# Squares and high parts of an image chunk moved ahead, and the first two chunks interleaved, in a convolution and attention kernel on eight cores

### What does this kernel compute?

```python
def unfold(x):                      # 3x3 patches: (b, 32*9, 64*64)
    xp = jnp.pad(x, ((0, 0), (0, 0), (1, 1), (1, 1)))
    patches = jnp.stack([xp[:, :, i:i + H, j:j + W] for i in range(K) for j in range(K)], axis=2)
    return patches.reshape(x.shape[0], C * K * K, H * W)

def emha(x, wr, br, wqkv, we, be):
    xr = jnp.einsum('bdn,ed->ben', x, wr) + br[None, :, None]
    t = xr.transpose(0, 2, 1)
    q, k, v = jnp.split(t @ wqkv.T, 3, axis=-1)
    ...                             # 8 heads of 18, four spans of 1024 tokens
    attn = jax.nn.softmax(jnp.einsum('bhsnd,bhsmd->bhsnm', q, k) * SCALE, axis=-1)
    o = jnp.einsum('bhsnm,bhsmd->bhsnd', attn, v)
    ...
    return jnp.einsum('ben,fe->bfn', o, we) + be[None, :, None]

t = x
for wr, br, wqkv, we, be in three layers:
    cols = unfold(t)
    cols_n = layernorm_cols(cols, ln_g, ln_b)     # mean and deviation over the 288 patch values
    cols = emha(cols_n, wr, br, wqkv, we, be) + cols
    t = fold(cols)                                # sums the overlapping patches back
return x + jax.nn.elu(conv3x3(t, conv_w, conv_b))
```

### What was edited?

The image loads, squares, high parts, sums and low parts of a chunk get slots of their own (`image_slots`); for most chunks the squares go into slots 10, 11 and 15 and the high parts into 22, 24 and 25 of the chunk before. The first slots' chunks 0 and 1 are interleaved, chunk 1's sums and the low parts of chunks 0 and 1 go from GpSimd to VectorE, and chunk 2's statistics and products go in between the products for the maxima. A step's maxima are turned one slot later where the fourth slot of the step ahead is slot 1 of a chunk.

```diff
 CHUNK_SPAN = 32
+
+
+def image_slots(g):
+
+    if g == LEAD or g % CHUNKS == 0:
+        return -5, (0, 1, 2), (3, 4, 5), 0, 3
+    if g % CHUNKS == 1:
+        return -15, (-13, -9, -8), (-2, 0, 1), -4, 3
+    return -28, (-22, -21, -17), (-10, -8, -7), -4, 3
+
+
+def at_slots(which):
+
+    return {BEGIN[g] + q: (g, k) for g in BEGIN for k, q in enumerate(which(*image_slots(g)))}
+
+
+IMAGE_LOAD = at_slots(lambda load, squares, highs, sums, lows: (load,))
+SQUARES = at_slots(lambda load, squares, highs, sums, lows: squares)
+HIGHS = at_slots(lambda load, squares, highs, sums, lows: highs)
+SUMS = at_slots(lambda load, squares, highs, sums, lows: (sums,))
+LOWS = at_slots(lambda load, squares, highs, sums, lows: (lows,))
 VALUE_SLOTS = (6, 7)
...
         return 1
-    return 4 if any(q in (17, 25) for _, q in active((n - 1) * KT + 3)) else 3
+    return 4 if any(q in (1, 17, 25) for _, q in active((n - 1) * KT + 3)) else 3
 
...
 
+        def image_low_parts(eng, g):
+
+            ch = Chain(eng, image_low, 3 * g)
+            for k in range(3):
+                eng.wait_ge(image_high, 3 * g + k + 1)
+                rows, low = (slice(0, P), 2 * k + 1) if k < 2 else (slice(C, 2 * C), 2 * k)
+                ch.link(eng.tensor_tensor(flat_rows(x_split[rows, g % 2, low, :]), block(g, k, rows=rows),
+                                          flat_rows(x_split[rows, g % 2, 2 * k, :]), ALU.subtract))
+
         def low_part(eng, g, t):
...
             store_part(1, 2)
-            for n in range(1, AHEAD + 1):
+            for n in range(1, RING):
                 load_qk(n)
             for t in range(3):
                 store_part(2, t)
-            for n in range(AHEAD + 1, RING):
-                load_qk(n)
 
...
                         store_new(p)
-                for g, at in BEGIN.items():
-                    if slot == at - 5:
-                        load_image(g)
+                if slot in IMAGE_LOAD:
+                    load_image(IMAGE_LOAD[slot][0])
                 for g, q in active(slot):
...
 
-            def rest_and_values(g):
+            def rest(g):
                 qkv_rest(g)
                 turn_rstd(g)
-                if g + 1 < LEAD and g:
-                    stats(g + 1, pro_stat)
+
+            def all_values(g):
                 for j in (2, 3, 0, 1):
                     v_tokens(g, j)
-
-
 
...
             stats(1, pro_stat)
-            rest_and_values(0)
+            rest(0)
 
             pe.wait_ge(wprep_out, 2)
             queries_keys(1)
             spread_rstd(1, pro_rstd)
-            rest_and_values(1)
-            queries_keys(2)
-            spread_rstd(2, pro_rstd)
+            all_values(0)
+            rest(1)
+            all_values(1)
             pe.wait_ge(identb_made, 1)
...
                     if (n, i) == (0, 2):
-                        qkv_rest(2)
-                        turn_rstd(2)
+                        stats(2, pro_rstd)
+                    if (n, i) == (0, 3):
+                        queries_keys(2, (0,))
+                    if (n, i) == (0, 5):
+                        spread_rstd(2, pro_rstd)
+                    if (n, i) == (0, 6):
+                        queries_keys(2, (1,))
+                    if (n, i) == (1, 0):
+                        rest(2)
                     if n == 1 and i == 3:
...
                     take_weights(0, 2)
-                    square_mean(0, pro_stat)
-                    log_std(0)
-                    guess_std(0)
-
+
+            def chunk_std(g, bank):
+                square_mean(g, bank)
+                log_std(g)
+                guess_std(g)
+
+            chunk_std(0, pro_stat)
             act.wait_ge(wprep_out, 2)
-            for g in range(LEAD):
-                take_rstd(g, pro_rstd)
-                high_part(g, 0)
-                high_part(g, 1)
-                if g == 1:
-                    for k in range(3):
-                        image_high_part(2, k)
-                take_rtok(g)
-                middle_part(g, 0)
-                middle_part(g, 1)
-                high_part(g, 2)
-                middle_part(g, 2)
-                if g == 0:
-                    for k in range(3):
-                        square(2, k)
-                if g + 1 < LEAD:
-                    square_mean(g + 1, pro_stat)
-                    log_std(g + 1)
-                    guess_std(g + 1)
-                    take_v(g, 1)
-                    take_v(g, 0)
+            take_rstd(0, pro_rstd)
+            high_part(0, 0)
+            high_part(0, 1)
+            chunk_std(1, pro_stat)
+            middle_part(0, 0)
+            middle_part(0, 1)
+            take_rtok(0)
+            high_part(0, 2)
+            middle_part(0, 2)
+            take_rstd(1, pro_rstd)
+            high_part(1, 0)
+            high_part(1, 1)
+            middle_part(1, 0)
+            middle_part(1, 1)
+            for k in range(3):
+                square(2, k)
+            take_v(0, 1)
+            take_v(0, 0)
+            for k in range(3):
+                image_high_part(2, k)
+            take_rtok(1)
+            high_part(1, 2)
+            middle_part(1, 2)
+            take_v(1, 1)
+            take_v(1, 0)
+            chunk_std(2, pro_rstd)
+            take_rstd(2, pro_rstd)
+            high_part(2, 0)
+            high_part(2, 1)
+            middle_part(2, 0)
+            middle_part(2, 1)
+            take_rtok(2)
+            high_part(2, 2)
+            middle_part(2, 2)
             store_c(0)
...
                         take_weights(u + 1, tap)
+                if slot in SQUARES:
+                    square(*SQUARES[slot])
+                if slot in HIGHS:
+                    image_high_part(*HIGHS[slot])
                 if slot - 1 in VALUE_SLOTS:
                     take_v(LEAD - 1, 1 - VALUE_SLOTS.index(slot - 1))
                 for g, q in active(slot):
-                    if q < 3:
-                        square(g, q)
-                    elif q < 6:
-                        image_high_part(g, q - 3)
                     if q == 6:
...
             chunk_sums(dve, 0)
+            image_low_parts(dve, 0)
             take_low_weights(0, 2)
             take_biases(0)
             for s in range(STD_STEPS):
                 inverse_std(0, s, pro_stat)
+            chunk_sums(dve, 1)
             dve.wait_ge(spread_in, 16)
             dve.tensor_copy(identb[:, :], ident[:, :]).then_inc(identb_made, 1)
-            for g in range(LEAD - 1):
-                scale(g, 0)
-                scale(g, 1)
-                residue(g, 0)
-                residue(g, 1)
-                scale(g, 2)
-                if g:
-
-                    dve.wait_ge(l_done, 3)
-                    low_part(dve, g, 0)
-                    low_part(dve, g, 1)
-                residue(g, 2)
-                if g:
-                    low_part(dve, g, 2)
-                for s in range(STD_STEPS):
-                    inverse_std(g + 1, s, pro_stat)
-            scale(2, 0)
-            scale(2, 1)
+            scale(0, 0)
+            scale(0, 1)
+            image_low_parts(dve, 1)
+            inverse_std(1, 0, pro_stat)
+            residue(0, 0)
+            inverse_std(1, 1, pro_stat)
+            residue(0, 1)
+            inverse_std(1, 2, pro_stat)
+            inverse_std(1, 3, pro_stat)
+            low_part(dve, 0, 0)
+            low_part(dve, 0, 1)
+            scale(0, 2)
+            residue(0, 2)
+            scale(1, 0)
+            scale(1, 1)
+            low_part(dve, 0, 2)
+            for t in range(2):
+                residue(1, t)
+            for t in range(2):
+                low_part(dve, 1, t)
+            scale(1, 2)
+            residue(1, 2)
+            low_part(dve, 1, 2)
             for n in range(AHEAD):
                 for i in range(KT):
                     for half in range(2):
                         row_max(n, i, half)
 
-                    if (n, i) == (0, 1):
+                    if (n, i) == (0, 3):
+                        inverse_std(2, 0, pro_rstd)
+                    if (n, i) == (0, 4):
+                        for s in range(1, STD_STEPS):
+                            inverse_std(2, s, pro_rstd)
+                    if (n, i) == (0, 6):
+                        scale(2, 0)
+                    if (n, i) == (0, 7):
+                        scale(2, 1)
                         residue(2, 0)
+                    if (n, i) == (1, 0):
                         residue(2, 1)
-                    if (n, i) == (0, 2):
+                    if (n, i) == (1, 1):
                         scale(2, 2)
-                    if (n, i) == (0, 3):
+                    if (n, i) == (1, 2):
                         residue(2, 2)
...
             shift_products(0)
-            image_low_parts(0)
-            pool.wait_ge(pre_step, STD_STEPS)
-            chunk_sums(pool, 1)
-            image_low_parts(1)
-            for t in range(3):
-                low_part(pool, 0, t)
```

(19 more changed lines are left out.)

### Where does the old version spend its time?

The page is one execution under the profiler, slowest core; times in us unless marked ns, Lnnn a source line. Parts: engine busy times, 40 slices in busy tenths (PEclk is TensorE's granted clock), DMA queues, the critical chain, the costliest instruction groups (busy, mean ns, idle before and its releaser), DMA issues.

```text
span 1633.8 us, 68666 instructions; the slowest of 8 cores (1624.3 to 1633.8 us)
## 1 busy us (share of the span) xinstructions
PE 1553.2 (95%) x29673; PEld 977.2 (60%) x29673; DVE 1257.6 (77%) x2502; ACT 1086.2 (66%) x2118; POOL 431.5 (26%) x512
## 2 busy tenths in 40 slices
PE   5799999999999999999999999999999999999798
PEld 3546665666566666666566566666656656665265
DVE  4698887888688788788887787887888887884243
ACT  3366776786577777687776676786778776776110
POOL 4421221232324223231332332232223152410000
PEclk9789998999999999999999999999999999999899
DMA  4322123233332233122243342142122244224220
GB/s 136 118 76 60 55 72 109 70 106 93 111 109 87 67 111 102 57 81 63 63 132 82 97 137 82 52 133 81 60 64 83 71 128 126 73 66 84 68 63 6
DMA packets 111716, 140.29 MB, mean 86 GB/s; under 512 B 41750, under 2 KB 73102, under 8 KB 111285
## 3 DMA queue, kind: packets, MB, share of 16 engines
q1 hardware_dynamic: 108469, 134.77, 28.4%
q10 hardware_dynamic: 2944, 1.13, 0.3%
HBM read 102.00 MB, written 33.05 MB: 83 GB/s over the span
## 4 chain that ended last, share of the span: by engine, by line
PE 76%; DVE 11%; DMA 4%; ACT 3%; issue 2%; SPq 2%; POOL 1%; ACTq 1%; POOLq 0%; DVEq 0%
PE score L1039 18%; PE wsum L1053 16%; PE two L1030 16%; DVE mxs L1630 8%; PE aux L975 6%; PE aux L998 5%; PE aux L1019 4%; PE score L1242 3%; DMA Q<-cT 2%; ACT Pt L1364 2%; PE aux L944 1%; PE aux L985 1%; ACTq L1370 1%; DVE cparts L1647 1%; DMA t_pad<-tnew 1%
## 5 line engine op out<-in xcount | busy, mean ns | idle before, releaser
L1630 DVE TENSOR_REDUCE mxs<-two 128x1 f32<-128x512 f32 x1536 | 1015.9, 683 | 230.8 <-PE two L1030 225.3
L1364 ACT ACTIVATE Pt<-score 128x512 f32<-128x512 f32 x1536 | 891.7, 597 | 334.6 <-PE score L1039 317.2
L1039 PE MATMUL score<-Q,K 111*32 111x512 bf16 x6144 | 621.3, 385 | 29.4 <-ACT Pt L1364 17.1
L1030 PE MATMUL two<-K,Q 108*32 108x512 bf16 x6144 | 623.8, 387 | 7.6 <-DVE mxs L1630 6.9
L1053 PE MATMUL wsum<-Pt,Vh 128*32 128x128 f32 x12288 | 587.6, 273 | 0.1
L1053 PEld LDWEIGHTS wsum<-Pt,Vh 128*32 128x32 f32 x12288 | 389.8, 110 | 200.4 <-issue 15.3
L1039 PEld LDWEIGHTS score<-Q,K 111*32 111x32 bf16 x6144 | 174.3, 95 | 195.5 <-ACT Pt L1364 126.1
L1030 PEld LDWEIGHTS two<-K,Q 108*32 108x32 bf16 x6144 | 175.8, 95 | 42.7 <-DVE mxs L1630 32.2
L1922 POOL CAST parts<-resid 128x512 bf16<-128x512 f32 (+1 forms) x63 | 31.8, 505 | 412.7 <-DVE resid L1623 412.7
L1888 POOL COPY Vh<-Vall 128x144 f32<-128x144 f32 x96 | 29.4, 307 | 387.3 <-PE wsum L1053 354.6
L975 PE MATMUL aux<-x_split,w_split 128*128 128x512 f32 (+1 forms) x322 | 112.5, 448 | 1.2 <-POOL x_split L1865 1.2
(11 more groups left out here) (186 smaller groups left out, 1050.0 us busy)
## 6 DMA issues: line engine op xcount, KB each, us to landing
qkp<-parts SPq DMA_DIRECT2D x48, 384.0 KB, 2.9
Q<-qkp SPq DMA_DIRECT2D x96, 108.0 KB
K<-qkp SPq DMA_DIRECT2D x96, 108.0 KB
o_pad<-On SPq DMA_DIRECT2D x384, 20.6 KB
blocks<-t_pad SPq DMA_DIRECT2D x112, 65.8 KB, 2.4
blocks<-t_pad SPq DMA_DIRECT2D x54, 131.5 KB, 2.8
Q<-qkp SPq DMA_DIRECT2D x96, 72.0 KB
K<-qkp SPq DMA_DIRECT2D x96, 72.0 KB
```

The costliest lines, as they stand in the source:

```text
L1030: last = mm(maxima_bank(e)[32 * j:32 * j + 32, :], Q6[0:PROD, b, i * P + 32 * j:i * P + 32 * j + 32], K6[0:PROD, b, half * BANK:(half + 1) ...
L1039: last = mm(score[half][32 * j:32 * j + 32, :], K6[:, b, i * P + 32 * j:i * P + 32 * j + 32], Q6[:, b, half * BANK:(half + 1) * BANK], sta ...
L1364: act.activation(Pt[:, i % 4, half * BANK:(half + 1) * BANK], score[half][:, :], ACT.Exp, scale=SCALE).then_inc(exp_done, 1)
L1630: dve.tensor_reduce(mxs[:, n % 2, half, i:i + 1], maxima_bank(e), AX_X, ALU.max).then_inc(max_done, 1)
```

### How fast was the old version?

| | before |
|---|---|
| time, median of 3 runs | 1636.54 us (1634.13 to 1706.9) |
| profiled execution | 1635.6 us; span 1633.8 us on its slowest core |
| busy, share of the span | PE 95%, DVE 77%, ACT 66%, POOL 26% |
| PE busy in 40 to 60, 60 to 80, 80 to 100 us | 15.04, 16.52, 19.15 us of 20, at granted clocks 0.79, 0.67, 0.68 |
| PE busy in 140 to 200, 200 to 400, 400 to 600 us | 59.05, 195.06, 194.03 us |
| PE busy in 600 to 1000 and 1000 to 1400 us | 391.39 and 390.43 us of 400, at granted clock 1.00 |
| first score product of the slots | at 90.8 us; the last at 1503.3 us, 768 slots |

### What was expected?

TensorE was taken to set the pace in the repeated slots, with a different limit at the start. From 1636.5 us, 9 us in the slots and 3 us net at the start came off: 1624 us, range 1609 to 1637.

### What happened to the run time?

The kernel now needs 0.82% more time.

The changed kernel takes 1649.62 us (median of 4 runs) against 1635.34 us before: a ratio of 1.0082, 95% interval 1.0057 to 1.0107, so it is slower by some 13 us. The profiled execution took 1651.3 us, with a span of 1649.5 us on its slowest core.

A forecast was written before the change was run, and what follows sets the result against it.

The forecast's parts named there:

- removes most of these waits: Repeated slots: squares and high parts under full-array products remove most TensorE waits for exponentials (17.1 us) and maxima (6.9 us).
- The size of the gain in the slots: Repeated slots: 9 us counted of TensorE's 17.1 us waiting for exponentials and 6.9 us for maxima.
- The later turn: Repeated slots: turning the maxima later takes a little off TensorE's 6.9 us of waits for the maxima on VectorE.
- the 12 us of the sum: Whole kernel: the forecast gains taken off 1636.5 us, 9 us in the slots and 3 us net at the start.
- The start: Before the first score product: sums and low parts on VectorE and interleaving bring maxima's products 7 us earlier, net 3 us.
- 4 us given back: Start: chunk 2's 5.2 us of products fall among the maxima, with its deviation and scaling on VectorE, costing 4 us.
- The way to a slower kernel: First phase stalls 10 us, maxima's transfer late 1.5 us over 21 chunks, no gain: about 1675 us; over 2% slower 0.04.

### Why was the prediction wrong?

The prediction was 1624 us, with a range of 1609 to 1637 us; the time is 1649.62 us, slower than before.

**The step that failed** is that moving the squares and high parts of a chunk under the slots with full-array products "removes most of these waits". It took for granted that the image blocks are in SBUF when ScalarE comes to the square, and gave their load no term. In four chunks they were not: in the changed kernel chunks 2 and 4 of the second and third layers load their image in the very slot in which SyncE issues the seven or eight loads of a fold, behind them. The first square waited 5.79, 4.91, 5.74 and 3.67 us for the blocks, the exponentials stood behind it on ScalarE, TensorE idled 13.8 us in the four stretches of 20 us, and in them its clock was granted at 0.83, 0.83, 0.83 and 0.91. This is the main cause of the measured outcome: with the image load issued ahead of the fold's loads, and nothing else changed, the kernel took 1631.52 us instead of 1649.62 us (ratio to the kernel before 0.9959 instead of 1.0082, so some 20 us), and with the load left late but the squares of those chunks five slots later, 1627.47 us (0.9947, some 22 us). With the loads, squares, high parts, sums and low parts of all chunks back in their old slots and the rest of the change kept it took 1638.7 us, against 1636.93 us for the kernel before in the same session.

The profile before had the sign of it. At the first chunk of the second layer its chain of work, on its slowest core, reads (start and length in us; line 694 is a fold's last load, tnew the fold's result on its way to DRAM, line 465 the image load):

```profile
425.08 0.57 SPq L694
425.69 6.99 DMA t_pad<-tnew
432.69 0.03 SPq L559
432.75 0.62 SPq L465
433.41 2.48 DMA blocks<-t_pad
435.91 0.02 ACT late_img L1401
```

and ScalarE's timeline ends that wait with

```profile
435.91 0.63 ACT L1401 ACTIVATE late_img<-blocks 128x512 f32<-128x512 f32 x1 [6.06 <-DMA blocks<-t_pad]
```

There the image load waited for a fold's store to land, a dependency and not an order of issue, but with the same effect: a square that stood for 6.06 us with exponentials behind it. A change that moves loads and squares of many chunks has to be read against the fold's slots; the prediction does not name them. This wait at the second layer's first chunk is still there: 4.0 to 6.0 us on the eight cores of the kernels with the load first and with the later squares, 1.4 to 4.5 us with the old slots. It was not pursued.

**The size of the gain in the slots**, 9 us, was about right once the collision is out. By the ratios the kernel with the load first is 8 us faster than the one with the old slots (1638.7 us), and the one with the later squares 10 us, each give or take some 4 us. The waits of TensorE for exponentials fell from 17.5 us with the old slots to 10.4 and 10.3 us. In the changed kernel 24.7 us of them stand, but 13.7 us are the four collisions; the 11.0 us that are left show that the move did elsewhere what was forecast. The later turn was to take a little off the waits for the maxima: they were 6.4 and 6.9 us on two cores before and are 5.7 to 7.2 us in these three kernels, so nothing of it shows. Of the 12 us of the sum, the whole change without the collision gives 7 to 9 us against the kernel before.

**The start** was forecast as 7 us earlier for the maxima's products, 4 us given back, 3 us net. Counted from the first weight product, as the median of the eight cores, those products came 50.2 us later before and 44.3 us in the changed kernel, 5.9 us earlier; in its three variants, with the same start, 42.7 to 43.0 us. The phase from there to the first score product grew from 23.1 to 27.1 us, which is the 4 us given back. From the first weight product to the first score product it is 73.0 us before, 71.5 us in the changed kernel and 69.8 to 70.2 us in the variants: a net of 1.5 to 3.2 us. So this term held in the traces, but the time does not show it: the kernel with only the start and the turn changed has a ratio of 1.001 (0.9992 to 1.0027), and what takes the gain back is not shown. The trace shows one thing that the 7 us left out, in ScalarE's timeline of the changed kernel:

```profile
53.65 0.72 ACT L1377 ACTIVATE parts<-qn,cq 128x512 bf16<-128x512 f32 x1 [4.52 <-DMA qkp<-parts]
```

Chunks 0 and 1 use one buffer for their parts. Interleaved, chunk 1's first high part came so early that on core 3 it had to wait 4.52 us for the store of chunk 0's parts, which took 7.21 us to land; on the other cores it waited 1.0 to 3.0 us. What this wait costs was not tried.

**The way to a slower kernel** was named with two mechanisms that did not act as told: VectorE stalling the first phase of the maxima by 10 us, and the later turn making their transfer late by 1.5 us in 21 chunks. (With none of the gain these terms add up to 1678 us, not to the 1675 us that the prediction gives.) The first phase grew by the 4 us of the sum and not by 10, and TensorE's waits for the transfer are 6.9 us in the changed kernel and 7.5 to 12.0 us in its variants, against 8.2 us before: at most 4 us more, not 31.5.

The Trainium skill, DMA: Bandwidth & Descriptors, Rules for kernel authors, says to issue a transfer early and to wait on its semaphore late. The runs agree on the late wait (with the squares five slots later, 1627.47 us), and show that the slot in which an issue is written is not yet when it happens: the load was written 23 slots earlier than before, and what counted was what stood ahead of it on SyncE.

### What carries over to other kernels?

Work that is moved earlier on an in-order engine puts its inputs on the path of everything behind it: for each moved operation look up when its input lands, which transfers are issued ahead of that load in program order, and what else waits behind the operation. Where a new slot falls on the slot of a bulk transfer, issue the small, urgent load first, or let the consumer come some slots later; here the one was worth some 20 us, the other some 22 us. A wait of the same operation for the same load in the trace before, even a single one, is the sign to look for.

### What did the runs show of the hardware?

The seven transfers of one chunk's image load (chunk 2 of the second layer) landed 2.0 to 3.8 us after their issue where SyncE issued them ahead of a fold's seven loads, and 3.8 to 6.7 us after it right behind them: so of that load's delay the later issue (4.9 us) was only part. The Trainium skill, DMA: Bandwidth & Descriptors, Queues, rings and completion order, says that descriptors are consumed in ring order on each DMA engine; the landing times agree with that, though no run here separates it from the sharing of bandwidth.

A pause of 4.19 us on TensorE cost more than its length: the products after it took 0.62 to 0.64 us a group instead of 0.39, and the granted clock of that stretch of 20 us was 0.83. The groups stayed at that pace, half the usual one, from 504.14 to 508.8 us, and for 3.5 to 5 us behind the other three pauses. An estimate from these rows: half of some 18 us, so 9 us lost, beside the 13.8 us of idle time. Together that is near the 20 to 22 us that the two variants gave back.
